# GpSimd's order of indirect DMAs in the edge stage of a graph network: scatters and gathers taken in turn

**Profiler page.** One profiled execution on the slowest core, in us unless ns is written; L12 is line 12 of the kernel. 1 busy time (PEld: TensorE's weight loads), 2 busy tenths in 40 slices (PEclk: granted clock), 3 DMA queues, 4 the chain that ended last, 5 costly groups with the idle time before them and its releaser, 6 DMA issues.

```text
span 7155.7 us, 144628 instructions
## 1 busy us (share of the span) xinstructions
PE 4927.0 (69%) x26387; PEld 4314.7 (60%) x26388; DVE 3928.7 (55%) x17426; ACT 1495.2 (21%) x4983; POOL 4701.4 (66%) x4832
## 2 busy tenths in 40 slices
PE   3788888888888888888888887555545444444444
PEld 2567776767776777677776776555445444444343
DVE  5544445666666666666666666555444444444443
ACT  1333333333333333333333332000100000000000
POOL 2677777777777777777777763000177777777775
PEclk9565557677667676766677677555655555555555
DMA  6111111121121112112112111111100000000001
GB/s 159 23 26 26 26 26 39 38 41 38 37 40 39 38 38 40 37 37 40 37 37 40 37 34 31 40 40 37 21 13 13 13 13 13 13 13 13 13 13 20
DMA packets 512339, 231.50 MB, mean 32 GB/s; under 512 B 409038, under 2 KB 486829, under 8 KB 511430
## 3 DMA queue, kind: packets, MB, share of 16 engines
q0 software_dynamic: 153824, 119.45, 9.1%
q1 hardware_dynamic: 357782, 93.26, 7.0%
q10 hardware_dynamic: 624, 17.76, 0.7%
HBM read 168.33 MB, written 81.31 MB: 35 GB/s over the span
## 4 chain that ended last, share of the span: by engine, by line
POOL 61%; issue 25%; DVEq 5%; DVE 4%; PE 2%; DMA 2%; POOLq 0%; ACT 0%; SPq 0%; ACTq 0%
POOL records L650 21%; POOL ring L682 21%; POOL ring L640 19%; DVEq L359 3%; DVE acc L1344 1%; DVEq L1388 1%; DVEq L1344 1%; DVE oht L1388 0%; DMA row_next<-in_sd 0%; DVE ring L1388 0%; DMA raw<-by_d_sd,row_i 0%; PE bank L947 0%; PE bank L980 0%; PE bank L948 0%; PE bank L990 0%
## 5 line engine op out<-in xcount | busy, mean ns | idle before, releaser
L682 POOL DMA_INDIRECT ring<-h_rows,ring x1568 | 1487.3, 949 | 1192.8 <-DMA h_rows<-ring 715.4
L650 POOL DMA_INDIRECT records<-rec,pos x1664 | 1656.5, 995 | 656.5 <-issue 503.0
L640 POOL DMA_INDIRECT ring<-h_rows,sidx x1568 | 1546.8, 986 | 514.1 <-issue 458.9
L1344 DVE TENSOR_TENSOR acc<-acc,bank 128x65 f32 x3648 | 808.5, 222 | 1035.3 <-issue 768.0
L1087 PE MATMUL bank<-ring,ohd 128*128 x1984 | 457.0, 402 | 992.0 <-issue 962.7
L1087 PEld LDWEIGHTS bank<-ring,ohd 128*128 128x128 f32 x1984 | 435.8, 329 | 1012.7 <-issue 1011.5
L1344 DVE TENSOR_TENSOR xs<-xs,bank 128x32 f32 x1984 | 367.6, 185 | 1146.3 <-PE bank L1087 722.6
L947 PE MATMUL bank<-wdst,ring 96*128 96x128 f32 x3328 | 959.7, 385 | 31.2 <-DVEq L1300 19.8
L948 PE MATMUL bank<-wsrc,cmb 113*128 113x128 f32 x3328 | 917.2, 372 | 0.0
L947 PEld LDWEIGHTS bank<-wdst,ring 96*128 96x128 f32 x3328 | 779.1, 287 | 37.6 <-issue 37.4
L948 PEld LDWEIGHTS bank<-wsrc,cmb 113*128 113x128 f32 x3328 | 776.1, 286 | 0.0
(11 more groups left out here) (235 smaller groups left out, 7550.9 us busy)
## 6 DMA issues: line engine op xcount, KB each, us to landing
ring<-records SPq DMA_DIRECT2D x124, 536.0 KB
cmb<-by_d_ea SPq DMA_DIRECT2D x1664, 8.0 KB
records<-rec,pos POOLq DMA_INDIRECT x1664
ring<-h_rows,sidx POOLq DMA_INDIRECT x1568, 2.4
ring<-h_rows,ring POOLq DMA_INDIRECT x1568, 2.4
by_d_ea<-in_ea ACTq DMA_DIRECT2D x8, 1579.0 KB, 19.0
h_rows<-h SPq DMA_DIRECT2D x1, 2496.0 KB, 18.5
records<-tail_rec SPq DMA_DIRECT2D x4, 536.0 KB, 13.4
```

Source lines behind the costliest of these rows:

```text
L640: nc.gpsimd.indirect_dma_start(out=hring[:, m * W + r * U + u, :], out_offset=None, in_=h3_rows, in_offset=bass.IndirectOffsetOnAxis(ap=si ...
L650: nc.gpsimd.indirect_dma_start(out=records, out_offset=bass.IndirectOffsetOnAxis(ap=pos[:, r, u:u + 1].bitcast(U32), axis=0), in_=rec[:, r ...
L682: nc.gpsimd.indirect_dma_start(out=h2g[:, t % (RING * W), :], out_offset=None, in_=h2_rows, in_offset=bass.IndirectOffsetOnAxis(ap=dst_til ...
L1344: return nc.vector.tensor_tensor(to, to, src[:, u * width:(u + 1) * width], ALU.add)
```

**Timings so far.**

| what | before |
|---|---|
| time, median of 3 runs | 7157.34 us (7152.61 to 7161.99) |
| profiled execution, its own time | 7157.26 us |
| span of the profiled execution | 7155.7 us |
| TensorE matmul (PE), busy | 4927.0 us (69%) |
| VectorE (DVE), busy | 3928.7 us (55%) |
| GpSimd (POOL), busy | 4701.4 us (66%) |
| chain that ended last, by engine | POOL 61%, issue 25%, DVE's queue 5% |
| chain, GpSimd by line | L650 (scatter) 21%, L682 (second layer's gather) 21%, L640 (edges' gather) 19% |

**Reference program.**

```python
h = jnp.maximum(_layernorm(x), 0.0)
x_p, x_f = h[src], h[dst]
flow_in = jnp.concatenate([jnp.concatenate([x_f, x_p, edge_attr], axis=1),
                           jnp.concatenate([x_p, x_f, edge_attr], axis=1)], axis=0)
flow = jax.nn.relu(flow_in @ Wf1 + bf1) @ Wf2 + bf2
total = jax.ops.segment_sum(flow, jnp.concatenate([dst, src]), num_segments=N)
x = x + jax.nn.relu(total @ Wn1 + bn1) @ Wn2 + bn2
h = jnp.maximum(_layernorm(x), 0.0)
return x + jax.ops.segment_sum(h[dst], src, num_segments=N)
```

**Modification.** The waits for positions, records and indices are taken out into functions of their own and come first; then, for each of the group's four tiles, one scatter and one gather are issued. Where there is nothing left to gather, the scatters stand alone. The gathers at the start, ahead of the first scatter, are as before. The instructions are the same ones, in another order.

```diff
-            def gather_h3(s, m, r):
+            def indices_of(s, m, r):
                 if r == 0:
                     pool.wait_ge(sidx_ready, s * 8 + m + 1)
                     pool.sem_inc(pool_tick, 1)
-                for u in range(U):
-                    nc.gpsimd.indirect_dma_start(
-                        out=hring[:, m * W + r * U + u, :], out_offset=None, in_=h3_rows,
-                        in_offset=bass.IndirectOffsetOnAxis(ap=sidx[:, m, r * U + u:r * U + u + 1].bitcast(U32), axis=0)).then_inc(gat[r], 16)
-
-            def scatter_records(i, r):
+
+            def gather_tile(m, r, u):
+                nc.gpsimd.indirect_dma_start(
+                    out=hring[:, m * W + r * U + u, :], out_offset=None, in_=h3_rows,
+                    in_offset=bass.IndirectOffsetOnAxis(ap=sidx[:, m, r * U + u:r * U + u + 1].bitcast(U32), axis=0)).then_inc(gat[r], 16)
+
+            def records_of(i, r):
                 pool.wait_ge(pos_ready, i * R + r + 1)
                 pool.sem_inc(pool_tick, 1)
                 pool.wait_ge(relu_ready, i * R + r + 1)
                 pool.sem_inc(pool_tick, 1)
-                for u in range(U):
-                    nc.gpsimd.indirect_dma_start(
-                        out=records, out_offset=bass.IndirectOffsetOnAxis(ap=pos[:, r, u:u + 1].bitcast(U32), axis=0),
-                        in_=rec[:, r, u, :], in_offset=None, bounds_check=end, oob_is_err=False).then_inc(sct[r], 16)
+
+            def scatter_tile(r, u):
+                nc.gpsimd.indirect_dma_start(
+                    out=records, out_offset=bass.IndirectOffsetOnAxis(ap=pos[:, r, u:u + 1].bitcast(U32), axis=0),
+                    in_=rec[:, r, u, :], in_offset=None, bounds_check=end, oob_is_err=False).then_inc(sct[r], 16)
 
             def edges(s, gathers):
                 for m in range(8):
                     for r in range(R):
                         m2, r2 = m + (r + LEAD) // R, (r + LEAD) % R
-                        scatter_records(s * 8 + m, r)
+                        records_of(s * 8 + m, r)
                         if m2 < gathers:
-                            gather_h3(s + m2 // 8, m2 % 8, r2)
+                            indices_of(s + m2 // 8, m2 % 8, r2)
+                        for u in range(U):
+                            scatter_tile(r, u)
+                            if m2 < gathers:
+                                gather_tile(m2 % 8, r2, u)
             for g in range(LEAD):
-                gather_h3(0, g // R, g % R)
+                indices_of(0, g // R, g % R)
+                for u in range(U):
+                    gather_tile(g // R, g % R, u)
             edges(0, 10)
             with pool.Fori(1, NTW // 8) as s:
                 edges(s, 10)
```

**Forecast.** GpSimd's back-to-back indirect DMAs were taken to bound the edges' stage; 0.18 us more in each of 392 mixed groups, about 70 us, put at 75 for dearer first gathers, gave 7232 us, range 7130 to 7290.

**After the run.** Change in run time: +0.47%.

| | before | after |
|---|---|---|
| time, median | 7157.29 us (7150.26 to 7161.99, 8 runs) | 7190.26 us (7186.64 to 7193.20, 8 runs) |
| ratio | | 1.0047, 95% interval 1.0036 to 1.0058 |
| span of the profiled execution | 7155.7 us | 7196.7 us |
| GpSimd busy | 4701.4 us | 4741.3 us |

The change makes the kernel slower by 33 us. The profiled execution of after took 7198.20 us, some 8 us above that median, and the one of before lies on its median, so the two traces differ by 41 us.

The account below looks back on a forecast made before the run.

Parts of the forecast that it names:

- What bounds the stage: Edges' stage: GpSimd's back-to-back indirect DMAs with 0.30 us between set the pace, 10.26 us a group; TensorE only follows.
- The main cause: Edges' groups: an instruction just after a switch of kind costs more; switches go from two to eight a group.
- every instruction pays the first one's price: Edges' mixed groups: 8.00 us of work instead of about 7.82, 0.18 us in each of 392, about 70 us.
- The 5 us added for dearer first gathers: Edges' stage: some first gathers are dearer than in the quiet rows, so about 70 us was put at 75.
- The way to the other side: Edges' groups: group change makes first ones slow, alternation hides it; 7.68 us a group, 55 us less, 7102 us; faster 0.17.

**Why the prediction was right in kind and wrong in size.**

**What bounds the stage: right.** The prediction said that GpSimd's own instructions, back to back with 0.30 us between, set the end of the edges' stage, and that where the transfers land buys nothing. With scatters and gathers in turn GpSimd's idle time ahead of them changed by about half a microsecond for each kind, its instructions took 37 us more, and the stage's last scatter came 37.7 us later.

**The main cause: right.** The kernel is 33 us slower (7157.29 to 7190.26 us) because an indirect DMA of GpSimd takes longer when the one ahead of it was of the other kind, and the change puts each of some 3100 of them in that place. In an undisturbed group before, the scatters took 1.01, 1.00, 0.98 and 0.98 us and the gathers 0.99, 0.98, 0.95 and 0.94; in turn they take about 1.015 and 0.97 each. That is 4 x 1.985 = 7.94 us in place of 7.83, 0.11 us in each of the 388 groups that have both, 43 us; the traces show 37 us of it, 47 on the scatters and 10 back on the gathers, in an execution of after that lies 8 us above the median. Three measurements bear it out. With twice as many in each run (eight scatters, then eight gathers) the kernel was faster than before, 0.9979 of its time, with 30 us less work on GpSimd. In that kernel a group's first scatter fell to 0.98 us when a scatter stood ahead of it, so neither the group's start nor its new index columns make it dear. And in the second layer, with a scatter put between any two gathers, a gather took 0.966 us against 0.946, and still 0.963 when every transfer had landed before it was issued: the price is GpSimd's own, not that of transfers in flight.

The Trainium skill (DMA: Bandwidth & Descriptors, "SWDGE vs HWDGE vs iDMA") says that a DMA issued from GpSimd has its descriptors computed by software on GpSimd's own cores. The traces agree as far as they go: the 0.94 to 1.02 us are spent on GpSimd whether or not a transfer is under way. What in that software remembers the last kind, no run here shows.

**The size: wrong.** The forecast was 7232 us, 75 us more than before; 33 us more were measured. The step that failed is "every instruction pays the first one's price", by which a group would have taken 8.00 us in place of 7.82, some 70 us in all. For the scatters that was a little low (1.015 against 1.01, 8 us too little over the stage). For the gathers it was too high: 0.97 against 0.99, so 4 x 0.02 x 388 = 31 us too much. The group before takes 7.83 us and not 7.82, since its third gather takes 0.95, which makes the step some 4 us smaller. With these three the 70 us come to 43. The price of the first gather had been read behind a run of four scatters. It depends on how long that run was: behind a single scatter a gather pays about 0.02 us, and the next gather nothing (0.96, then 0.94 us, in the second layer); behind two or more it pays about 0.04 and the next one 0.03. A scatter's price shows no such dependence: once in the trace after, a run of scatters follows a single gather, and its first two took 1.02 and 1.01 us. With two scatters and two gathers by turns, half as many switches as in the change, the prices were the full 1.01, 1.00, 0.99 and 0.98, and the kernel took 7200.64 us, 1.0068 of the time before: the prices read from the trace before fit that order (7.96 us in place of 7.83, 50 us over the stage; 47 were measured), and missed this one because no row of it showed a run of one.

**The 5 us added for dearer first gathers: wrong in sign.** Some instructions are stretched to between 1.1 and 1.4 us. Counted in the traces from 400 to 4300 us, 129 took over 1.07 us before and 120 after, and 104 and 102 of them overlap the same VectorE product of two operands in SBUF. The timeline after, VectorE and GpSimd:

```profile
2629.96 0.56 DVE L1364 TENSOR_TENSOR prod<-prod,ohs 128x392 f32<-128x392 f32 x1
2630.02 1.34 POOL L641 DMA_INDIRECT ring<-h_rows,sidx  x1 [0.31 <-issue]
```

Here the product had 0.50 us left when the gather began, and the gather takes 1.34 us in place of 0.97. What decides is which of the two begins first. In the trace before, 143 instructions began while that product was running, and the 104 stretched ones are all among them; of the 273 in which the product began later, none was stretched. After, it is 102 of 121, and none of 286. The stretch is what was left of the product, less some 0.1 us: 0.25 us left gave 0.17 us more, 0.50 left gave 0.40, and those with little left were not stretched. The other 25 before and 18 after are not explained. The new order moves the stretches from gathers to scatters, and their sum falls slightly: the scatters' mean rose by 29 ns, of which about 22 are the undisturbed price (0.9925 to 1.015), and the gathers' fell by 6 ns although their undisturbed mean rose by about 5. By these figures, which are good to a few ns, the stretches cost some 12 us more on one kind and some 17 less on the other, so some 5 us less in all.

The Trainium skill (SBUF — State Buffer, "Who interferes with whom") says that a VectorE instruction with two SBUF inputs contends with a GpSimd instruction that reads SBUF. The traces agree: the product reads two operands in SBUF, the indirect DMAs their row numbers (`sidx` or `pos`), and 104 of the 143 instructions that began while it ran were stretched. Nothing was run that takes the product away.

**The way to the other side** was that the first instructions are dear for the change of group and that alternation would hide it, for 7102 us. Two measurements rule it out: a group's first scatter took 0.98 us behind another scatter, and in the second layer, where no group changes, a gather behind a lone scatter took 0.966 us against 0.946.

**What to carry to other kernels.**

Where GpSimd's indirect DMAs stand back to back, their order is itself a cost: keep scatters together and gathers together (in the edges' stage runs of eight were the longest tried), and look at the first two instructions of each run against the rest to see what there is to gain. Read a price per switch off rows with the run length that the new order will have; where there are none, give the forecast both bounds (here the first instruction's price and the middle of the stair). Only then look at those that GpSimd waits for: with runs of eight over half of the 30 us that GpSimd saved came back as waiting, all of it where the stage starts and ends.

**What was not expected of the hardware.**

- Half the switches cost no less: two scatters and two gathers by turns took 1.0068 of the time before (1.0055 to 1.0082), single turns 1.0047 (1.0036 to 1.0058). A gather's price doubles from one scatter ahead of it to two, and then grows no more.
- The price of a switch seems to outlast idleness: after 715 us without an instruction the first gather behind the last scatter still took 0.99 us and the fourth 0.94. What such an idle time does behind a gather, no run shows; one of 2 us between gathers left them at 0.943.
- An indirect DMA that begins while this kernel's VectorE product of two operands in SBUF runs takes longer by what is left of the product less some 0.1 us (0.40 us more with 0.50 left); one that began before the product does not. This is read off the traces and was not tried by a change.
- Another table and another row size cost nothing between gathers (0.945 us). A gather with a bounds check, in turn with one without, took 1.008 us against 0.946; how much of the scatters' 0.98, and of what they pay behind a gather, comes with their bounds check was not tried.
